# Batch and chunk loops of a two-layer graph kernel written out, with a plain ring of three unit buffers

**Trace summary.** One profiled execution on the slowest core, in us unless ns is written; L12 is line 12 of the kernel. 1 busy time (PEld: TensorE's weight loads), 2 busy tenths in 40 slices (PEclk: granted clock), 3 DMA queues, 4 the chain that ended last, 5 costly groups with the idle time before them and its releaser, 6 DMA issues. The chain is left out here.

```text
span 2570.7 us, 39214 instructions
## 1 busy us (share of the span) xinstructions
PE 2326.8 (91%) x10768; PEld 1918.4 (75%) x10768; DVE 1947.3 (76%) x3067; ACT 1636.1 (64%) x2717; POOL 1075.0 (42%) x803
## 2 busy tenths in 40 slices
PE   0498998999999899899899999997999999999997
PEld 0386786777777777778678777775888888888886
DVE  4486777778677778687777877855788888888887
ACT  4465646656746655665665674444788788788784
POOL 0242333243234233233333333424666667667663
PEclk9999999999999999999999999998999999999998
DMA  9547945965975885795695595131122122222221
GB/s 200 109 120 176 237 112 138 244 152 127 225 171 137 201 196 129 176 230 126 160 239 129 136 240 129 34 123 68 38 95 98 65 98 94 69 98 89 74 98 49
DMA packets 170702, 348.99 MB, mean 136 GB/s; under 512 B 30464, under 2 KB 81152, under 8 KB 155136
## 3 DMA queue, kind: packets, MB, share of 16 engines
q1 hardware_dynamic: 155136, 254.39, 40.2%
q10 hardware_dynamic: 15360, 92.29, 13.1%
HBM read 279.45 MB, written 67.11 MB: 135 GB/s over the span
## 5 line engine op out<-in xcount | busy, mean ns | idle before, releaser
L947 PE MATMUL bank<-unit_hi,feat 128*128 128x512 f32 x2048 | 821.2, 401 | 119.1 <-DVE unit_lo L748 46.6
L558 ACT CAST unit_hi<-at 128x1024 fp32r<-128x1024 f32 x512 | 533.1, 1047 | 451.2 <-PE bank L949 422.6
L948 PE MATMUL bank<-unit_lo,feat 128*128 128x512 f32 x2048 | 811.4, 396 | 0.0
L949 PE MATMUL bank<-unit_hi,feat 128*128 128x512 f32 x2048 | 810.2, 396 | 0.0
L668 POOL TENSOR_TENSOR unit_lo<-at,unit_hi 128x1024 fp32r<-128x1024 f32 x136 | 346.4, 2547 | 825.1 <-ACT unit_hi L558 825.1
L748 DVE TENSOR_TENSOR unit_lo<-at,unit_hi 128x1024 fp32r<-128x1024 f32 x376 | 477.7, 1277 | 179.4 <-ACT unit_hi L558 179.1
L947 PEld LDWEIGHTS bank<-unit_hi,feat 128*128 128x128 f32 x2048 | 393.2, 192 | 230.2 <-POOL unit_lo L668 47.4
L949 PEld LDWEIGHTS bank<-unit_hi,feat 128*128 128x128 f32 x2048 | 392.7, 192 | 84.4
L948 PEld LDWEIGHTS bank<-unit_lo,feat 128*128 128x128 f32 x2048 | 393.4, 192 | 79.2
L1327 PE MATMUL bank<-w2s,s_hi 128*128 128x512 f32 x1024 | 364.7, 400 | 3.8 <-DVE out L1220 3.8
L1154 POOL TENSOR_TENSOR sum_sq<-sum_sq,sq 128x512 f32<-128x512 f32 x224 | 292.4, 1305 | 76.2 <-ACT sq L1122 51.5
(11 more groups left out here) (95 smaller groups left out, 3064.8 us busy)
## 6 DMA issues: line engine op xcount, KB each, us to landing
sum_rows<-adj ACTq DMA_DIRECT2D x224, 256.0 KB, 4.8
x_rows<-adj SPq DMA_DIRECT2D x176, 256.0 KB, 5.8
third<-adj SPq DMA_DIRECT2D x148, 256.0 KB, 6.6
sum_rows<-adj SPq DMA_DIRECT2D x148, 256.0 KB, 6.9
agg_scratch<-agg ACTq DMA_DIRECT2D x32, 1024.0 KB, 7.7
agg_in<-agg_scratch SPq DMA_DIRECT2D x32, 1024.0 KB, 5.1
feat_x<-x SPq DMA_DIRECT2D x256, 64.0 KB, 6.1
third<-x SPq DMA_DIRECT2D x512, 32.0 KB, 1.9
```

The source lines that it names most:

```text
L558: act.copy(ring_view(unit_hi, c, u), at_unit(c, u)).then_inc(hi_ready, 1)
L947: pe.matmul(out, f_hi, hi[:, tt, :], start=(t == 0), stop=False)
L948: pe.matmul(out, f_hi, lo[:, tt, :], start=False, stop=False)
L949: last = pe.matmul(out, f_lo, hi[:, tt, :], start=False, stop=(t == NT - 1))
```

**Timings so far.**

| | us |
|---|---|
| median of 3 runs | 2564.11 (2562.22 to 2569.58) |
| profiled execution | 2572.55 |
| its span in the trace | 2570.7 |
| PE busy | 2326.8 (91%) |
| VectorE (DVE) busy | 1947.3 (76%) |
| ScalarE (ACT) busy | 1636.1 (64%) |
| GpSimd (POOL) busy | 1075.0 (42%) |
| instructions recorded | 39214 |

**Reference program.**

```python
# x: (8, 2048, 256), adj: (8, 2048, 2048), w0: (256, 256), W1: (256, 1024), W2: (1024, 256), all float32
d = (adj.sum(-1) + 1e-5) ** -0.5
adj_norm = d[..., :, None] * adj * d[..., None, :]
x = layernorm(x + adj_norm @ (x @ w0) + bias0)
agg = epsilon * x + adj @ x
h = agg @ W1 + b1
h = silu(h * rsqrt(mean(h * h, -1) + 1e-6) * rms_w)
y = layernorm(x + h @ W2 + b2)
```

**Patch.** The batch loop of `aggregate` and the chunk loop of `dense` become Python loops: all eight batches and all 32 chunks are written out, and each wait compares with a constant. The place of a unit in the ring becomes its number over all batches modulo three, without skipped places, and ScalarE waits, for each unit, for the one three before it. The order of the work on each engine and all sizes stay.

```diff
--- before.py
+++ after.py
@@ -109,8 +109,6 @@
 
 
 
-SHIFTS = (9, 25)
-
 POOL_UNITS = ((1, 4, 7), (1, 3), (3,), (2, 5), (2, 4), (2, 6), (2, 6), (1, 3, 6))
 DVE_SUMS = (13,)
 
@@ -154,7 +152,6 @@
     XS = 4
     X1S = 2 * TPC
     PAIRS = NT // UT
-    assert (UNITS + len(SHIFTS)) % RING == 0
 
     with ExitStack() as ctx:
         def sb(name, shape, dt=F32):
@@ -249,26 +246,17 @@
 
         def over_batches(eng, body):
 
-            with eng.Fori(0, last_batch) as b:
-                body(b, False)
-            body(last_batch, True)
-
-
-
-        def slot_of(v):
-
-            return (v + (v >= SHIFTS[0]) + (v >= SHIFTS[1])) % RING
-
-        def units_before(v):
-
-            return max(w for w in range(v - UNITS, v) if slot_of(w % UNITS) == slot_of(v)) + 1
+            for b in range(B):
+                body(b, b == last_batch)
+
+
 
         def at_unit(c, u):
             j = c % NJ
             return at[:, UT * u:UT * u + UT, j * CH:(j + 1) * CH]
 
-        def ring_view(ring, c, u):
-            return ring[:, slot_of(c * UPC + u), :].rearrange("p (t n) -> p t n", t=UT)
+        def ring_view(ring, b, c, u):
+            return ring[:, (b * UNITS + c * UPC + u) % RING, :].rearrange("p (t n) -> p t n", t=UT)
 
         def pool_splits(c, u):
 
@@ -382,8 +370,7 @@
 
             def wait_all(*waits):
 
-                values = [v if isinstance(v, int) else sp.to_reg(v) for _, v in waits]
-                for (semaphore, _), value in zip(waits, values):
+                for semaphore, value in waits:
                     sp.wait_ge(semaphore, value)
 
             def load_rows(b, k, first, *waits):
@@ -454,8 +441,6 @@
                 load_x_pair(0, p, (act_summed, used + 1), (transposed, used + 1))
 
             def body(b, is_last):
-                if not is_last:
-                    sp.to_reg(b * (N * D) * 4)
                 for c in range(1, CPB + 1):
                     for u in range(UPC):
                         if (c, u) == (1, 0):
@@ -554,8 +539,8 @@
                     act.wait_ge(transposed, b * NT + TPC * (c + 1))
                 if c >= NJ and u == 0:
                     act.wait_ge(eps_added, b * NJ + c - NJ + 1)
-                act.wait_ge(unit_free, b * UNITS + RING + units_before(c * UPC + u))
-                act.copy(ring_view(unit_hi, c, u), at_unit(c, u)).then_inc(hi_ready, 1)
+                act.wait_ge(unit_free, b * UNITS + c * UPC + u + 1)
+                act.copy(ring_view(unit_hi, b, c, u), at_unit(c, u)).then_inc(hi_ready, 1)
 
             def split_agg(b, c):
 
@@ -665,8 +650,8 @@
 
             def split_unit(b, c, u):
                 pool.wait_ge(hi_ready, b * UNITS + c * UPC + u + 1)
-                pool.tensor_tensor(ring_view(unit_lo, c, u), at_unit(c, u),
-                                   ring_view(unit_hi, c, u).bitcast(F32), ALU.subtract).then_inc(pool_lo, 1)
+                pool.tensor_tensor(ring_view(unit_lo, b, c, u), at_unit(c, u),
+                                   ring_view(unit_hi, b, c, u).bitcast(F32), ALU.subtract).then_inc(pool_lo, 1)
 
             def invert(b):
 
@@ -745,8 +730,8 @@
                 if pool_splits(c, u):
                     return
                 dve.wait_ge(hi_ready, b * UNITS + c * UPC + u + 1)
-                dve.tensor_tensor(ring_view(unit_lo, c, u), at_unit(c, u),
-                                  ring_view(unit_hi, c, u).bitcast(F32), ALU.subtract).then_inc(dve_lo, 1)
+                dve.tensor_tensor(ring_view(unit_lo, b, c, u), at_unit(c, u),
+                                  ring_view(unit_hi, b, c, u).bitcast(F32), ALU.subtract).then_inc(dve_lo, 1)
 
             def find_deg(b, tiles):
 
@@ -937,7 +922,7 @@
                             pe.wait_ge(dve_lo, b * (UNITS - POOL_TOTAL) + n - pool_units(n))
                         if c % NJ == 0:
                             pe.wait_ge(feat_lo, b * 2 * NT + c // NJ * NT + UT * (u + 1))
-                        hi, lo = ring_view(unit_hi, c, u), ring_view(unit_lo, c, u)
+                        hi, lo = ring_view(unit_hi, b, c, u), ring_view(unit_lo, b, c, u)
                         for tt in range(UT):
                             t = UT * u + tt
                             for ob in range(DK):
@@ -1035,13 +1020,9 @@
 
             for o in range(NJ):
                 step(0, o)
-            if B > 2:
-                with eng.Fori(1, B) as m:
-                    for o in range(NJ):
-                        step(m, o)
-            elif B == 2:
+            for m in range(1, B):
                 for o in range(NJ):
-                    step(1, o)
+                    step(m, o)
             for o in range(3):
                 step(B, o)
 
```

**After the run.** The kernel now needs 1.5% less time.

The changed kernel takes 2532.19 us (median of 4 runs, 2527.33 to 2534.03), the kernel before beside it 2566.85 us. The ratio is 0.9849, 95% interval 0.9827 to 0.9872: about 39 us, where 22 were forecast. The two medians lie 35 us apart, the spans of the profiled executions, 2532.2 and 2570.7 us, 38.5 us.

A forecast was written before the change was run, and what follows sets the result against it. The prediction took PE as the limit in the aggregation and as busy without a break in the dense part. Its terms 12 + 3 + 7 = 22 us gave 2564 - 22 = 2542 us; it predicted 2543 us, 2531 to 2557 in 8 of 10 cases.

The forecast's parts named there:

- The jump: Aggregation, seven batch starts: PE idles 20 us through the batch loop's jump; 60% counted as won, 12 us.
- The clock: Behind long waits at batch starts: granted clock 0.57 for 4 us costs 1.7 us; avoided at perhaps two starts, 3 us.
- The skipped places: Ring in the aggregation: PE's 0.89 us wait at unit 9 goes in eight batches, 7 us; nothing won at unit 25.
- The dense part: Chunk loop of dense: PE is busy without a break at the loop's ends too, so writing it out brings nothing.
- The way to the other side: Straight code fetched too slowly: about 2 us stall per batch and four chunks, 15 in all, about 2585 us; slower 0.06.

**Why the prediction was right in its direction and wrong in its size.**

**The main cause.** The gain has two halves, the loops and the skipped places. With all loops written out but the skipped ring places kept, the kernel took 0.9923 of the time before, 20 us less; with PE's batch loop alone put back into that kernel it was at 1.0011. What PE's loop costs is the branch at the end of each pass: the six that return took PE's sequencer 5.35 to 8.67 us in the kernel before, PE's matmuls in hand cover 3.7 us of that, and the rest is PE's wait. Inside each of them a transfer of PE's instructions begins, 3.1 to 3.3 us before PE's next matmul; the branch most likely waits for it. The same branch took the other engines 0.04 to 0.07 us. Over seven starts PE was idle 21.55 us before and 3.37 us after the change. The other half is the skipped places: the whole change gives 0.985 to 0.986, so they are worth some 16 us more (0.9923 - 0.9860 = 0.0063 of 2570 us). The forecast failed at two of its terms: it priced the skipped places at 7 us, and the lower clock behind the starts at 3 us where it was 6.9.

**The jump, forecast at 12 us for the waits: right.** The prediction took the start at which VectorE's piece had ended 3.1 us before PE began for a jump, against the releaser that the row names. The trace after (PE begins 0.11 us behind the piece) and the run with PE's loop alone (the piece ended at 509.98, PE began at 515.32) bear that out. It kept only 60% of 20 us, since the next units come just in time and part would come back as waits. The starts gave 18.2 us, and PE's waits at units 1 to 6 of the seven batches rose from 4.5 to 10.5 us: 12.2 us stayed. That six of the seven starts follow a return and the last one the loop's end, it did not see. The Trainium skill, Advanced Engine Details and Errata, section Control Flow Timing, gives a branch as about 51 ns and a compare with a branch as about 108 ns; by that alone the six returns would cost under 1 us, an estimate. The traces show that size where PE's branch does not return (0.08 us), on the other engines (0.04 to 0.07 us) and at PE's returns in the dense part (0.21 to 0.24 us), but 5.35 to 8.67 us at PE's returns in the aggregation. The measurement decides.

**The clock, forecast at 3 us at two starts: too small.** Before, the granted clock in the 4 us behind the seven starts was 0.50, 1.00, 0.59, 0.57, 1.00, 0.61 and 1.00; after, it is 1.00 at all seven. The share that is missing, times 4 us, is 6.9 us. The price of 1.7 us for one start was right; what failed is the count, as four of the seven had waits of 3.4 us and more. PE's busy time in the aggregation fell by 9.5 us with the same number of matmuls; the rest lies behind later waits. Behind unit 30 the clock was 0.57 to 0.67 in five of eight batches before and 1.00 in all after; behind unit 37 it was 1.00 before and 0.57 to 0.67 in three after. That is 3.4 us in sum.

**The skipped places, forecast at 7 us: the step that failed most.** Units are counted from 0 to 63 within a batch. The wait of 0.89 us at unit 9 was read rightly and went in all eight batches, 7.1 us. The error was to price the skips by the wait that PE shows at the skipped unit, and to say that nothing is won at unit 25. There PE waited only 0.9 us over the eight batches, but one skipped place at unit 9 alone cost 10 us, and one at unit 25 alone 13 us, though PE's waits at that unit stayed under 0.1 us. With the place at 25 skipped, two units wait for the one two before them. The second of these casts comes 1.2 us late, 0.45 us of that lives on through the GpSimd split and VectorE's, and PE waits 2.02 instead of 1.66 us five units later. In four of eight batches the clock then falls to 0.57 to 0.63 behind that wait, where without the skip it is 1.00. In the traces this gives 4.3 us of waits and 5.0 us of busy time. In the change itself the waits at units 30 and 38 fell by 3.6 and 3.2 us over the eight batches, and kept skips with all loops written out kept them (16.1 and 11.6 us, against 16.3 and 10.6 before). Why a slightly longer wait is followed by the lower clock in some batches and not in others is open.

**The dense part, forecast at nothing.** The loop's returns there took PE's sequencer only 0.21 to 0.24 us each. PE's busy time there is the same (784.3 and 784.4 us) and the span of that part fell by 3 us. In the trace before PE waited 3.1 us in sum for transfers of agg_in there, after 0.2; but in a second trace of the changed kernel it was 2.1 us, and with the same loop written out and other parts changed such waits were 1.1 to 5.9 us, so they come without the loop too. Whether the loop adds to them is open: in the trace before four of the five, 2.5 us, come 3.5 to 4.7 us after such a return. Forecasting nothing was right within 3 us.

**The way to the other side, 2585 us by slower fetching of straight code.** It did not come about. The recorded transfers of instructions were 2.31 MB before and 2.05 MB after: the looped program loaded its bodies anew with each pass anyway, and the written-out one has fewer instructions (32140 against 39214 recorded), since the operations on registers that the loops need are gone. In neither part has PE a new wait of 2.1 us or more.

Summed: forecast 12 + 3 + 7 = 22 us; in the traces 12.2 for the starts, 6.9 for the clock behind them, 7.1 at unit 9, 6.8 at units 30 and 38, 3.4 for the clock behind units 30 and 37, 3 in the dense part: 39.4 us. The spans differ by 38.5. Two traces of the changed kernel differ by 3 us, so no term is better known than that.

**What stays open.** What sets the length of a return on PE: 5.35 to 8.85 us at a batch's end, 3.62 to 3.88 us with the loop turned by two chunks, 0.21 to 0.24 us in the dense part. Inside the long ones the transfer of instructions begins 2.6 to 6.0 us after the branch; no run varied that alone. What the other engines' loops cost is open in part: their branches take 0.04 to 0.07 us, and with PE's loop in place writing all the others out gained nothing (1.0011, 0.9992 to 1.0030), but PE's loop written out by itself gave 11 us and not 20.

**What to carry to other kernels.**

Where the limiting engine runs a loop, look at its first instruction of a pass and at the branch ahead of it. If the piece it is said to wait for ended long before, and the branch takes microseconds, the wait is the jump. Price it at the idle time, less what comes back as waits at the next units (a third here), plus the lower clock behind it, counted at every start with such a wait. Writing PE's loop out alone took 11 of 2570 us here; turning it, so that the jump fell ahead of chunk 2, took 20 us off the kernel with PE alone in a loop. A buffer ring that skips a place should be priced by a run and not by the wait at that unit: the delay goes on through the engines that fill the ring, shows at other units, and a slightly longer wait there can be followed by the lower clock.

**What was not expected of the hardware.**

- A branch that returns took PE 5.35 to 8.85 us at a batch's end, 3.62 to 3.88 us where the loop was turned, and 0.21 to 0.24 us in the dense part; the same branch took the other engines 0.04 to 0.07 us. PE still has 3.7 us of matmuls in hand at a batch's end, and idles for the rest. Each long return holds a 16 KB transfer of instructions.
- A granted clock of 0.50 to 0.63 for 4 us stands behind the ten waits of 2.7 us and more at such returns; ahead of them it was 1.00.
- The instruction transfers of a looped program (2.31 MB) were no less than those of the same work written out (2.05 MB).
- A VectorE addition of two 128x256 tiles takes 0.42 us by itself and 2.13 to 2.17 us beside a GpSimd split that began 0.5 us before; that is how a late GpSimd split moves VectorE. The Trainium skill, GPSIMD Engine Reference, section 1. Specifications, states that the SBUF interfaces are shared with VectorE, with contention where a VectorE instruction has two SBUF inputs. These rows agree: the addition has two such inputs and ends within 0.3 us of the GpSimd split (591.94 and 591.67; 594.22 and 593.94).
